# First feed-forward projection by seven half-size products, 1024-token tiles, both weights streamed

**Profiler page.** How to read it: one execution, slowest core, us unless ns; L and a number is a source line. 1 busy time by engine, 2 the same in 40 slices (tenths; PEclk the granted TensorE clock), 3 DMA queues, 4 the chain that set the end, 5 groups by cost and what they waited for, 6 DMA issues and landing times.

```text
span 2787.6 us, 41136 instructions; the slowest of 8 cores (2756.9 to 2787.6 us)
## 1 busy us (share of the span) xinstructions
PE 2695.2 (97%) x13683; PEld 1278.7 (46%) x13958; DVE 1297.0 (47%) x2364; ACT 968.2 (35%) x1619; POOL 476.8 (17%) x437
## 2 busy tenths in 40 slices
PE   6999999999999999989999999999999999999998
PEld 2445454544444445434444444444444444444443
DVE  2678876667677755334134134134134134134224
ACT  2333333333333334432432432432432332342341
POOL 1211212333323312220110110110110110110110
PEclk9999999999999999999999999999999999999999
DMA  9999997999999998786586576576577477467453
GB/s 173 193 214 227 235 219 160 206 230 190 206 213 217 223 169 249 229 263 185 154 266 191 157 257 200 153 251 212 152 240 221 151 232 229 151 224 237 153 200 121
DMA packets 337726, 568.01 MB, mean 204 GB/s; under 512 B 213280, under 2 KB 249376, under 8 KB 308288
## 3 DMA queue, kind: packets, MB, share of 16 engines
q1 hardware_dynamic: 263136, 224.32, 34.7%
q10 hardware_dynamic: 31248, 226.77, 24.8%
q0 software_dynamic: 43136, 114.27, 17.4%
HBM read 464.08 MB, written 106.95 MB: 205 GB/s over the span
## 4 chain that ended last, share of the span: by engine, by line
PE 84%; DMA 8%; DVE 4%; issue 2%; SPq 2%; POOL 0%; ACT 0%; DVEq 0%; ACTq 0%; POOLq 0%
PE pB L816 30%; PE pB L805 27%; PE pR L631 10%; PE pR L636 6%; PE pR L689 6%; DMA wpq<-qo 3%; PE pR L816 2%; DMA x_fm<-xT 1%; DMA o2f<-ap 1%; PE pA L677 1%; PE pS L665 1%; PE pA L674 1%; PE pA L648 1%; DMA xr<-x1s 1%; SPq L449 1%
## 5 line engine op out<-in xcount | busy, mean ns | idle before, releaser
L816 PE MATMUL pB<-x_fm,WfcT 128*128 128x512 bf16 x3780 | 830.9, 379 | 4.0
L816 PEld LDWEIGHTS pB<-x_fm,WfcT 128*128 128x128 bf16 x3856 | 377.3, 98 | 454.9
L805 PE MATMUL pB<-piece,cb 128*128 128x512 bf16 x2509 | 554.9, 380 | 15.0 <-DVE cb L1006 11.2
L1006 DVE TENSOR_TENSOR cb<-h_sb 128x4096 bf16<-128x4096 bf16 x80 | 185.8, 2340 | 672.2 <-ACT h_sb L1158 672.2
L1158 ACT ACTIVATE h_sb<-pB,bfc_sb,svm 128x512 bf16<-128x512 f32 x482 | 368.2, 777 | 365.2 <-PE pB L816 364.9
L805 PEld LDWEIGHTS pB<-piece,cb 128*128 128x128 bf16 x2560 | 250.8, 98 | 316.5 <-issue 16.1
L1020 DVE SCALAR_TENSOR_TENSOR xr<-pB,svm,xr 128x512 f32<-128x512 f32 x384 | 272.4, 747 | 261.1 <-PE pB L805 244.2
L1213 ACT ACTIVATE junk<-xr 128x1024 bf16<-128x1024 f32 x62 | 65.5, 1057 | 695.7 <-PE pB L805 659.3
L631 PE MATMUL pR<-x_fm,WqT 128*128 128x512 bf16 x997 | 237.4, 384 | 27.4 <-ACT WqT L1242 25.4
L609 POOL DMA_DIRECT2D y<-xr x63 | 34.5, 548 | 1332.7 <-DVE xr L1040 1320.4
L689 PE MATMUL pR<-WoT,o2f 128*128 128x512 bf16 x981 | 240.1, 383 | 12.9 <-DMA o2f<-ap 9.7
(11 more groups left out here) (98 smaller groups left out, 2057.4 us busy)
## 6 DMA issues: line engine op xcount, KB each, us to landing
piece<-wpq ACTq DMA_DIRECT2D x216, 1024.0 KB, 7.5
xr<-x SPq DMA_DIRECT2D x64, 512.0 KB, 8.0
wst<-wfcT SPq DMA_DIRECT2D x64, 512.0 KB, 6.7
x1s<-xr POOLq DMA_DIRECT2D x64, 512.0 KB, 7.3
wst<-wprojT SPq DMA_DIRECT2D x64, 512.0 KB, 6.9
xr<-x1s SPq DMA_DIRECT2D x64, 512.0 KB, 7.8
y<-xr POOLq DMA_DIRECT2D x63, 512.0 KB, 4.5
x1b<-x1s POOLq DMA_DIRECT2D x16, 1024.0 KB, 9.2
```

What stands on the lines that cost most here:

```text
L805: return e.matmul(pM(p, s)[:], a, w[:, k % 8 * 512:k % 8 * 512 + 512], start=(k == 0), stop=(k == KH - 1))
L816: mm = e.matmul(ph, WfcT[fc // 8][:, dc * 1024 + fc % 8 * 128:dc * 1024 + fc % 8 * 128 + 128], x1_fm[:, dc * T1:(dc + 1) * T1], start=(dc ...
L1006: e.tensor_tensor(cb[i % 2][:].rearrange("p (f i) -> p f i", i=256), quarter(*a), quarter(*b), OP.add if sign > 0 else OP.subtract).then_i ...
```

**Timings so far.**

| | before |
|---|---|
| time, median of 3 runs | 2800.28 us |
| span of the profiled execution (slowest core, 6) | 2787.6 us |
| spans of the 8 cores in it | 2756.9 to 2787.6 us |
| PE busy | 2695.2 us, 97% |
| DVE / ACT / POOL busy | 1297.0 / 968.2 / 476.8 us |
| chain that ended last | PE 84%, DMA 8%, DVE 4% |
| 1462 to 1653 us: PE / DVE / ACT busy of 191 us | 190.05 / 66.12 / 63.07 us |
| 110 to 600 us: PE / DVE / ACT busy of 490 us | 477.63 / 367.76 / 181.39 us |
| 600 to 1100 us: PE / DVE / ACT busy of 500 us | 481.91 / 341.39 / 180.15 us |
| DMA busy share, 110 to 600 / 600 to 1100 / 1462 to 1653 us | 0.94 / 0.99 / 0.66 |
| granted PE clock, mean of core 6 | 0.992 |

**Reference program.**

```python
x = hidden                                  # (8, 8192, 1024) float32
x = layernorm(x + linear_attention(x, Wq, Wk, Wv, Wo))

def linear(x, W, b, A, B):                  # W: fake-quantised to 8 bits
    return x @ quant(W).T + b + 2 * (x @ A.T) @ B.T
h = gelu(linear(x, W_fc, ...))              # W_fc   (4096, 1024)
h = linear(h, W_proj, ...)                  # W_proj (1024, 4096)
y = layernorm(x + h)
```

**Modification.** The feed-forward stage goes over 8 tiles of 1024 tokens. The first projection is now also done by seven products: the output block of 2 x 128 features by 2 x 512 tokens (a "quad", 16 of them per tile) takes 7 products of 4 matmuls in place of 4 blocks of 8. DVE makes the four sums of activations (in `x2`) once per tile; the sums of weights are made with the quantisation in attention, four per pair of weight blocks, and written to DRAM with them. The products that share an output are accumulated further in the same PSUM bank (`start` only on products 1, 5 and 2); between them ACT or DVE copies the bank to SBUF where its value of that moment is needed, and DVE adds another bank to the copy ahead of the Gelu. Quads are worked in pairs, b = 0 and 1. The first 8 quads of tile 0 are still computed by whole blocks (32 of 8 matmuls, at the end of attention). The second projection keeps its seven products, over 1024 tokens, accumulated in the same manner, with quarter sums made in place in `h_sb`. `WfcT` is gone: first weights (0.9 MB per quad) and second weights (1 MB pieces) come through one ring of 7 buffers, loaded by ACT.

```diff
-KH = NFC // 2
-NPC = 8
-
-
-
-
-
-
-
-
-PRODUCTS = [
-    (4, [(0, 1, 1), (1, 1, 1)]),
-    (5, [(0, 0, 1), (1, 0, 1)]),
-    (2, [(0, 1, 1), (0, 0, -1)]),
-    (3, [(0, 0, 1), (1, 1, 1)]),
-    (6, [(0, 0, 1)]),
-    (0, [(1, 0, 1), (1, 1, -1)]),
-    (1, [(1, 1, 1)]),
-]
-NP = len(PRODUCTS)
-NUPD = 2 * sum(len(u) for _, u in PRODUCTS)
-
-
-COMBOS = [((0, 0), (0, 1), 1), ((0, 0), (1, 1), 1), ((0, 1), (1, 1), -1), ((1, 0), (1, 1), 1),
-          ((1, 0), (0, 0), -1)]
-NCB = len(COMBOS)
+T2 = 1024
+ROWS = T2 // 128
+NQ = 16
+NCQ = 8
+NRS = 7
 MAGIC = 12582912.0
+
+
+
+
+FC = [(1, 0, 0, "U"), (5, 3, 4, "W"), (6, 4, 5, "U"), (2, 1, 1, "V"), (7, 5, 2, "U"), (3, 6, 3, "W"),
+      (4, 2, 6, "U")]
+F_OF = {p: i for i, (p, _, _, _) in enumerate(FC)}
+GELUS = ["11", "22", "12", "21"]
+
+
+
+
+PJ = [(1, 0, 0, 0, "U", 0, 0), (2, 1, 1, 0, "V", 0, 0), (6, 4, 0, 1, "U", 0, 1), (5, 3, 0, 0, "V", 1, 1),
+      (7, 5, 0, 1, "U", 1, 1), (3, 2, 1, 0, "V", 0, 1), (4, 6, 1, 1, "U", 1, 0)]
+O_OF = {p[0]: i for i, p in enumerate(PJ)}
+NPJ = len(PJ)
+
+
+SUMS = [([(6, 1, 0, OP.subtract)],
+         [(4, 0, 3, OP.add), (5, 4, 1, OP.subtract), (7, 2, 5, OP.subtract)]),
+        ([(3, 7, 0, OP.subtract)],
+         [(4, 2, 3, OP.subtract), (5, 2, 7, OP.subtract), (6, 1, 4, OP.subtract)])]
+NSUM = 4
 
 
...
-    WfcT = [sb2(f"WfcT{i}", [128, 8 * 1024], BF16) for i in range(4)]
-    h_sb = sb2("h_sb", [128, NFC * T1], BF16)
-    x1_fm = sb2("x1_fm", [128, 8 * T1], BF16)
-    piece = [sb2(f"piece{i}", [128, KH // 2 * 512], BF16) for i in range(NPC)]
+    h_sb = sb2("h_sb", [128, 2 * NQ * T2], BF16)
+    ring = [sb2(f"ring{i}", [128, 4096], BF16) for i in range(3)]
+    x2 = sb2("x2", [128, 7 * 2048], BF16)
+    ring += [sb2(f"ring{i}", [128, 4096], BF16) for i in range(3, NRS)]
...
+    s1b = [sb2(f"s1b{i}", [128, 512], F32) for i in range(2)]
+    s5b = [sb2(f"s5b{i}", [128, 512], F32) for i in range(2)]
+    s2b = [sb2(f"s2b{i}", [128, 512], F32) for i in range(2)]
...
+    def bank_order(t):
+
+        if t == 0:
+            wo = 5 + ring_no[("w", 2 * NCH - 1)] % 3
+            return [0, 1, 2, 3, 4, fill_bank(NFILL - 2), fill_bank(NFILL - 1), wo]
+        return proj_banks(t - 1, "V") + proj_banks(t - 1, "U")
+
+    def proj_banks(t, kind):
+        o = bank_order(t)
+        return [o[i] for i in ((0, 1, 6, 7) if kind == "U" else (4, 5, 2, 3))]
+
+    def fc_bank(t, i, kind, b):
+
+        return pB[bank_order(t)[(6 * i + {"U": 0, "W": 2, "V": 4}[kind] + b) % 8]]
+
+    def load_piece(e, u):
+
+        if u >= len(uses):
+            return
+        if u >= NRS:
+            kind, t, i = uses[u - NRS]
+            if kind == "q":
+                e.wait_ge(p_f, f_no(w_of(t, i), 4))
+            elif i % 2 == 0:
+                e.wait_ge(p_ph, NPJ * t + i // 2 + 1)
+            else:
+                e.wait_ge(p_pr, o_no(t, i // 2, 3))
+        kind, t, i = uses[u]
+        dst = ring[u % NRS]
+        if kind == "q":
+            e.dma_start(out=dst[:, 0:3584].rearrange("p (c x) -> p c x", x=896),
+                        in_=wf_d[i, :, :, 1:8, :].rearrange("p c m f -> p c (m f)")
+                        ).then_inc(d_rs[u % NRS], 16)
+        else:
+            e.dma_start(out=dst[:], in_=wpq_d[PJ[i // 2][1], i % 2]).then_inc(d_rs[u % NRS], 16)
+
...
+        for f in range(NG + NS * (NCH + 1) - NSLOT, NFILL):
+            pe_fill(e, f)
+        for t in range(NT2):
+            qs = list(quads(t))
+            for i in range(len(qs) // 2):
+                for step in range(len(FC)):
+                    for b in range(2):
+                        pe_f(e, t, i, b, qs[2 * i + b], step)
+            for o in range(NPJ):
+                pe_product(e, t, o)
+
...
+    def pe_f(e, t, i, b, g, step):
+
+        p, m, xb, kind = FC[step]
+        w = w_of(t, g)
+        if p == 1:
+            piece = wait_piece(e, ("q", t, g))
+            if i == 0 and b == 0:
+                e.wait_ge(d_x1T, 32 * (t + 1))
+            if i >= 2:
+                e.wait_ge(v_c11, w - 3)
+            elif t > 0:
+                e.wait_ge(v_up, o_no(t - 1, 5, b) if i == 0 else o_no(t - 1, 6, 2 + b))
+            elif i == 0:
+                e.wait_ge(v_st, NCH - 1)
+            elif b == 0:
+                e.wait_ge(a_g, NFILL)
+            else:
+                e.wait_ge(v_r1, 2 * NCH)
+        elif p == 5:
+            if i >= 1:
+                e.wait_ge(a_h, h_no(w - 2, "21"))
+            elif t > 0:
+                e.wait_ge(v_up, o_no(t - 1, 5, 2 + b))
+            else:
+                e.wait_ge(v_ap, 2 * NCH)
+            if i == 0:
+                e.wait_ge(v_T, 4 * t + 1)
+        elif p == 6:
+            e.wait_ge(a_s1, w + 1)
+            if i == 0:
+                e.wait_ge(v_T, 4 * t + 2)
+        elif p == 2:
+            if i >= 1:
+                e.wait_ge(v_c12, w - 1)
+            elif t > 0:
+                e.wait_ge(v_up, o_no(t - 1, 6, b))
+            elif b == 1:
+                e.wait_ge(a_g, NFILL - 1)
+        elif p == 7:
+            e.wait_ge(v_s2, w + 1)
+            if i == 0:
+                e.wait_ge(v_T, 4 * t + 4)
+        elif p == 3:
+            e.wait_ge(v_s5, w + 1)
+        else:
+            e.wait_ge(v_c22, w + 1)
+            if i == 0:
+                e.wait_ge(v_T, 4 * t + 3)
+        piece = ring[use_no[("q", t, g)] % NRS]
+        bank = fc_bank(t, i, kind, b)
+        for kc in range(4):
+            mm = e.matmul(bank[:], piece[:, 896 * kc + 128 * m:896 * kc + 128 * m + 128],
+                          x2[:, 2048 * xb + 512 * kc:2048 * xb + 512 * kc + 512],
+                          start=(kc == 0 and p in (1, 5, 2)), stop=(kc == 3),
+                          skip_group_check=(p in (6, 7, 3, 4)))
+        mm.then_inc(p_f, 1)
+
...
+        done = NSUM * k + odd
+        for i, (out, a, b, op) in enumerate(SUMS[0 if fc else 1][odd]):
+            if odd and i == (2 if not fc else i) and i > 0:
+                e.wait_ge(v_cq, done + i)
+            e.tensor_tensor(part(out), part(a), part(b), op).then_inc(v_cq, 1)
...
+    def dve_f(e, t, i, kind):
+
+        for b in range(2):
+            w, g = w_of(t, quads(t)[2 * i + b]), i
+            U, W, V = (fc_bank(t, i, kd, b) for kd in "UWV")
+            if kind == "s5":
+                e.wait_ge(p_f, f_no(w, 5))
+                if w >= 2:
+                    e.wait_ge(a_h, h_no(w - 2, "22"))
+                e.tensor_copy(s5b[b][:], W[:]).then_inc(v_s5, 1)
+            elif kind == "s2":
+                e.wait_ge(p_f, f_no(w, 6))
+                if w >= 2:
+                    e.wait_ge(a_h, h_no(w - 2, "12"))
+                e.tensor_copy(s2b[b][:], U[:]).then_inc(v_s2, 1)
+            elif kind == "11":
+                e.wait_ge(p_f, f_no(w, 2))
+                e.wait_ge(a_s1, w + 1)
+                e.tensor_tensor(s1b[b][:], V[:], s1b[b][:], OP.add).then_inc(v_c11, 1)
+            elif kind == "22":
+                e.wait_ge(p_f, f_no(w, 7))
+                e.wait_ge(v_s5, w + 1)
+                e.tensor_tensor(s5b[b][:], U[:], s5b[b][:], OP.add).then_inc(v_c22, 1)
+            else:
+                e.wait_ge(p_f, f_no(w, 3))
+                e.wait_ge(v_s2, w + 1)
+                e.tensor_tensor(s2b[b][:], W[:], s2b[b][:], OP.add).then_inc(v_c12, 1)
+
...
+        for t in range(NT2):
+            lower = range(ROWS * t - 4, ROWS * t)
+            for i in range(len(quads(t)) // 2):
+                rows = lower if t > 0 and i == 0 else []
+                dve_f(e, t, i, "s5")
+                if i == 0:
+                    for gr in rows:
+                        dve_var2(e, gr)
+                elif i == 1 and t > 0:
+                    dve_norm(e, lower[2])
+                dve_f(e, t, i, "s2")
+                if i == 1 and t > 0:
+                    dve_norm(e, lower[3])
+                dve_f(e, t, i, "11")
+                dve_f(e, t, i, "22")
+                if i == 0 and t > 0:
+                    dve_norm(e, lower[0])
+                dve_f(e, t, i, "12")
+                if i == 0 and t > 0:
+                    dve_norm(e, lower[1])
+            dve_proj(e, t)
...
+    def act_f(e, t, i, kind):
+
+        for b in range(2):
+            g = quads(t)[2 * i + b]
+            w = w_of(t, g)
+            U = fc_bank(t, i, "U", b)
+            if kind == "s1":
+                e.wait_ge(p_f, f_no(w, 1))
+                if w >= 2:
+                    e.wait_ge(a_h, h_no(w - 2, "11"))
+                e.copy(s1b[b][:], U[:]).then_inc(a_s1, 1)
+            elif kind == "11":
+                e.wait_ge(v_c11, w + 1)
+                act_gelu(e, g, 0, s1b[b][:]).then_inc(a_h, 1)
+            elif kind == "22":
+                e.wait_ge(v_c22, w + 1)
+                act_gelu(e, NQ + g, 1, s5b[b][:]).then_inc(a_h, 1)
+            elif kind == "12":
+                e.wait_ge(v_c12, w + 1)
+                act_gelu(e, g, 1, s2b[b][:]).then_inc(a_h, 1)
+            else:
+                e.wait_ge(p_f, f_no(w, 4))
```

(151 more changed lines are left out.)

527 lines of the change are left out of this document (222 added, 305 removed).

**Predicted.** PE was taken to bound the feed-forward stage. 2800 - 104 (matmuls) - 12 (late sums) + 8 (first pairs) + 8 (attention) = 2700, stated as 2703 us for small unplaced stalls; range 2683 to 2760 us.

**After the run.** Change in run time: +5.3%.

The changed kernel is slower: 2947.49 us median, against 2800.28 us before; the ratio is 1.0526, with a 95% interval from 1.0504 to 1.0549. In the profiled executions the spans of the 8 cores average 2902 us (2860.7 to 2939.2), against 2774 us before, and the granted PE clock averages 0.962 against 0.993.

The account below looks back on a forecast made before the run.

Parts of the forecast that it names:

- 480 matmuls fewer in the first projection: First projection: 3616 matmuls in place of 4096, worth 104 us, all on PE's path.
- PE, ACT and DVE keep pace with each other: First projection: ACT's and DVE's work per pair of quads fits in PE's 12.1 us, so no steady stall.
- 0.6 us in hand: First projection's tightest link: the first bank's copy ends at 2.8 us, product 6 needs it at 3.45 us.
- 8 us at the first pairs of the tiles: First pair of each tile: squares, table loads and norms use up the slack, costing 8 us.
- The forecast of a slower kernel, 2920 us: First projection: 2.7 us weight-load issues on ACT make PE wait 3.7 us in each of 60 pairs; slower, chance 0.06.
- The load issues cost ACT 0.33 to 0.38 us: First projection, each pair: two load issues take ACT 0.33 us; 0.38 us for the finely cut store.
- The late quarter sums of the first tile no longer stop PE for 11.2 us: Tile 0: late row loads held up DVE's sums; they now have eight quads of time, some 12 us less.
- DMA in the feed-forward stage: Feed-forward stage: the prediction's sum has no DMA term here; it charges DMA only in attention, 8 us.
- Attention costs 8 us: Attention: DMA busy 0.94 to 0.99, DVE gains some 50 sums and a larger weight store; 8 us more.

Follow-up runs that it names:

- the kernel with the stops removed: Changed kernel with weight loads held behind transposing loads, row traffic spread, first-projection pieces issued by SP, tile 1's bf16 copy moved out of attention: 2725.79 us, 0.9785 to before.

**Why the prediction was wrong.**

The forecast was 2703 us, in a range from 2683 to 2760 us, and faster with a chance of 0.91; the kernel took 2947.49 us, 5.3% slower than before.

**Main cause.** The DMA had quiet times that other transfers lived on, and the change filled them. In the kernel before, all first weights sat in SBUF, so the DMA was idle in the second half of each first projection, and the transposing load of the next tile (a DMA that brings in 1 MB of activations and transposes them) began on a quiet DMA and landed in 10.6 us in the median. With both weights streamed there is no quiet time left, and three kinds of waiting grew, 194 us per core in all, against the 104 us of matmul work saved:

- *Waits for weights in the second projection.* The two transposing loads per tile, issued back to back into the stream of weight loads, took 39.6 us in the median and up to 88 us on the slowest core, a piece load issued beside them up to 77 us, and PE ran out of weights: 76 us per core, 128 us on the slowest, where the kernel before had waited 10 us there, for sums of activations. With the weight loads held back until the transposing loads had landed, these took 8.5 us and the wait was gone on all cores.
- *Stops in the first projection.* PE waited 79 us per core, 13 of them short waits at each tile's first pair. Most of the rest comes with the 2 MB copy of rows to bf16: in its company the issue of a weight load held ACT for 14 us, and PE with it. With the weight loads held back behind the transposing loads, a stop of 10 to 15 us came on every core in each of the six tiles in which this copy is issued, and in neither of the other two.
- *Attention.* 99 us of waits in place of 50.

With the weight loads held back behind the transposing loads, row loads and bf16 copies split and spread, the weight loads of the first projection issued by SP in place of ACT, and one bf16 copy moved out of attention, the feed-forward stage waited 15 us in place of 155 us and the kernel took 2725.79 us, ratio 0.9785 to before.

Point by point:

- *480 matmuls fewer in the first projection, 104 us, all on PE's path.* Right. In the kernel with the stops removed, a tile of 1024 tokens took 195.2 us, against 2 x 103.6 = 207.2 us before; 64 matmuls at 0.216 us are 13.8 us, less 1.7 us for the first pair's wait.
- *PE, ACT and DVE keep pace with each other, with 0.6 us in hand; no steady stall; 8 us at the first pairs of the tiles.* Right in kind, 13 us in place of 8. Undisturbed pairs of output blocks follow one another at 12.1 us, as forecast. The forecast of a slower kernel, 2920 us, stood on weight-load issues that hold ACT for 2.7 us in every pair. Such holds exist, but in 9 of 113 issues on the slowest core, and up to 14.2 us long. That its time was near the measured one is luck: it had neither the slow transposing loads nor attention.
- *The load issues cost ACT 0.33 to 0.38 us.* Mis-sized: 0.53 us for the loads of first weights (512 rows of 1792 bytes) when undisturbed, and up to 14.2 us beside the bf16 copy. It was taken from 1 MB loads in 128 rows, which the kernel before issued with no such copy beside them. Loads of that form were never held over 1.2 us in the changed kernel, though they took up to 77 us to land, but up to 9.2 us once the row loads were spread. How much the finely cut form adds was not varied by itself.
- *The late quarter sums of the first tile no longer stop PE for 11.2 us.* Right in kind: no wait for them is left. In the changed kernel the first tile paid 11 us to late weights instead on the slowest core; with the stops removed, 4.6 us at most in one wait on any core. The old wait fell into the stretch in which a row load took 22.4 us and a transposing load 39.9 us beside ten weight loads: a collision of the kind that the forecast left out was there, where it had read only the wait.
- *DMA in the feed-forward stage.* This is the step that failed, by being absent. The sum charged DMA in attention alone and had no term for weight loads colliding with transposing loads and copies, which measured 66 us per core more in the second projection and, without the short waits, as much in the first. The averages hid it: the stream asks no more bytes per matmul than the second projection did before, and the DMA share was 0.66. What mattered was when the DMA had been quiet.
- *Attention costs 8 us.* Mis-sized: 49 us more waiting, where the DMA share had been 0.94 to 0.99 already. Which transfer costs it stays open.
- The stops also cost clock, for which there was no term: about 30 us on the slowest core.

The range was too narrow for a sum in which DMA had been costed by one attention term alone.

**What to carry to other kernels.**

Before a stream is made continuous, list what used to run in its gaps, and when: transposes, casting copies, bursts of row loads. Bytes per second and the mean DMA share don't show the gaps; the 40 slices of the DMA row and the time to landing of each transfer do. Give transposing loads a quiet moment by holding the stream back, here for the 15 us that two of them took alone, while a filled ring feeds PE, and let no engine that PE waits on issue loads that can be held at issue.

**What the runs showed of the hardware that was not expected.**

- A transposing load of 1 MB (4096 packets of 256 bytes) lands in 8.5 us alone, also two in a row, and in up to 95.7 us beside weight loads, bf16 copies and row loads of the size here; a packet is then recorded with 0.18 us in place of 0.024 us. In the kernel before, a load followed by a 1 MB weight load every 3.5 us landed in 10.6 us in the median, and the one issued with three weight loads and two row loads under way and seven more weight loads to follow in 39.9 us. How much company it takes, and whether it is that of the same core or of the other seven, which all work in the same rhythm, was not separated.
- Ordinary 1 MB loads in the same stretch took 58.1 us in the median to land, though one of their packets is recorded with 0.58 us (422 packets, 38.0% of 16 engines over 40 us). At 8 packets per engine that is some 5 us by estimate, so most of the 58 us is waiting.
- The issue of a 0.9 MB load in 512 rows took 0.53 us free and 14.2 us beside a 2 MB copy issued by another engine, with 3 such loads of the same queue still to land.
- Stops of 10 to 35 us cost more than their length: behind a stop of 9.3 us the granted clock was 0.74 over 10 us and 32 matmuls took 9.5 us in place of 6.9.
